# Gate products and query scaling in a two-layer graph network on one Trainium2 core: operands exchanged, work moved between engines

## The chip, the cores and the metric

The kernel runs on one core of a Trainium2 chip. The metric is the device time of one execution in microseconds (us); the time of a version is the median over its runs, lower is better. The engines are named as in the profile: PE (TensorE, with its weight loads as PEld), DVE (VectorE), ACT (ScalarE), POOL (GpSimd) and SP (SyncE, which here only issues transfers). PSUM is the memory into which PE writes, SBUF the one from which it reads.

## The reference

Rows `x` (4096 x 128) pass four residual layers, each on the normalised rows: a masked attention with cosine scores, thirty steps of a recurrence, a second masked attention, and a mixture of eight experts in which each row uses only one.

```python
x = x + _L0_gnn_ref(_layernorm(x), adj, Wq, Wk)
x = x + _L0_ffn_ref(_layernorm(x)[None], ...)[0]
x = x + _L1_gnn_ref(_layernorm(x), adj, ...)
x = x + _L1_ffn_ref(_layernorm(x)[None], ...)[0]

# _L1_gnn_ref: q, k, v are linear in the rows
scores = q @ k.T / sqrt(d);  scores = where(adj > 0, scores, neg)
att = softmax(scores) @ v;   return elu(att)

# _L1_ffn_ref
H = gelu(xf @ W1 + b1)                       # 512 hidden features
probs = softmax(H @ Wg + bg);  assign = argmax(probs)   # 8 experts
out = probs[assign] * (H @ Wd[assign] + bd[assign])     # per row
```

## The kernel before

The 4096 rows are 32 tiles of 128, taken four at a time as eight chunks of 512. `k.x` holds all rows in SBUF. The stages are separate blocks that run one after the other, each with its own programs for the engines, which meet only by semaphores and at the ends of the blocks: first normalisation, weights, attention a, recurrence, `normalise_b` (L1069), `scale_queries` (L1200), `row_maxima` (L1276), attention b, `choose_experts` (L1390), `run_experts` (L1656). Within a block the order of each engine is the order in which its program is written.

Matrices that need more than 16 bits are split: `hi` is the value in 16 bits and `lo` the rest, and a product is three products of 16-bit tiles. A product of float32 operands appears in the trace as two passes, each with its own weight load.

**Second normalisation.** Query times key is computed as (row times a combined matrix `m_aug`) times row, so the normalised rows themselves are the keys. Per chunk, DVE makes the normalised rows `f` (L187, four instructions) with the reciprocal roots that POOL computes just before (`invert_rows`, L174 to L179, three instructions per chunk); PE transposes them; ACT copies the transposed chunk to `f_t` and to `sta_hi` and casts the rows to `row_hi`; DVE subtracts for `sta_lo` and POOL for `row_lo` (L1138). PE then multiplies each of the four row tiles with both halves of `m_aug` (L1182, 16 passes of 128 columns, row by feature). One half gives the length of each query row (ACT squares with accumulation, L1157); the other, the query rows, is kept by DVE in `g_rows` (L1116). Eight products per chunk with a vector of ones (L1190) sum the rows, from which `v_mean` follows (L1127). `f` and `f_t` have two buffers each.

**Query scaling.** Only then the largest length is known: POOL reduces it over the partitions (L1213), ACT takes the root, DVE makes the scale, multiplies every chunk of `g_rows` (L1241), PE transposes it (L1269), ACT casts it to `mov_hi` (L1224) and DVE subtracts for `mov_lo` (L1246). `row_maxima` does work only if a flag, computed from the largest length, is set; the trace of this input shows none.

**Choosing experts.** Per chunk c, PE turns the normalised rows (L1429, four transposes), computes the 512 hidden features (L1439 to L1441, twelve products of 512 columns, four groups h), and for the gate multiplies each 128 x 128 piece of the hidden values, as loaded weight, with eight columns of the gate matrix (L1449, 16 products, 32 passes of 8 columns per chunk). DVE adds the bias, finds the expert and its one-hot row (`choose`, L1535 to L1551); PE counts ranks within the expert (`ranks`, L1461 and L1463, 14 small products); DVE makes the row addresses (`places`, L1557 to L1565) and the gate weight (`weigh`, L1570 to L1575) from an Exp that ACT computes (L1502). POOL copies `x` beside the normalised rows (L1636) and scatters the chunk to DRAM with four indirect transfers (L1643). ACT's other work is a cast per chunk (L1488) and four Gelu (L1495); Gelu and Exp alternate, each with an ACT_TABLE_LOAD.

The order on PE is `turn_rows(c+2)`, `hidden(c+1)`, `logits(c)`, `ranks(c-1)`; on DVE `choose(c)`, `places(c-1)`, `weigh(c-1)`, and for the last chunk places, `table()` (the list of tiles that the next stage reads), then weigh. POOL sends chunk c after `weigh(c)` and after copying x for chunk c+2. When all 32 transfers have landed, the block ends and SP begins to load the sorted tiles (L1684). `KEEP_WARM` products (L1480) run on PE after the last ranks.

## Time and profile before

| what | us |
|---|---|
| time, median of 3 runs | 1477.67 |
| lowest and highest of the runs | 1471.68, 1481.14 |
| the profiled execution: its time | 1479.26 |
| the profiled execution: its span, first to last instruction | 1477.3 |
| busy: PE, PEld, DVE, ACT, POOL | 1324.2, 847.8, 1260.7, 1107.4, 753.3 |

The busy times overlap, as the engines run beside each other. They are sums over all stages; which engine limits a stage is read from the stage. The times in the rows below are counted from the first instruction of the profiled execution.

### The profile page before, as it was taken

Reading aid. Unit: us, or ns where it says so; the run is one execution under the profiler, and the core shown is the slowest. Engines: PE = TensorE matmul, PEld = TensorE weight load, DVE = VectorE, ACT = ScalarE, POOL = GpSimd, SP = SyncE. Lnnn points to the kernel's source line nnn. Section 1 sums busy time; section 2 is a strip of 40 time slices with the busy share of each in tenths; the row PEclk is TensorE's granted clock in tenths of the full one; section 3 lists DMA queues with packets and bytes.
Section 4 is the critical chain, followed back from the end, with each engine's and each line's share of the span. In section 5 each row is a group of like instructions: output and inputs, shape, how many; then the busy total and the mean of one; then the engine's idle time right before and its main releaser. Section 6 shows DMA issues by size and latency. Waiting matters only on the chain. (4 is left out here: it accounts for less than half of the span.)

```text
span 1477.3 us, 28445 instructions
## 1 busy us (share of the span) xinstructions
PE 1324.2 (90%) x7975; PEld 847.8 (57%) x8035; DVE 1260.7 (85%) x2250; ACT 1107.4 (75%) x1784; POOL 753.3 (51%) x795
## 2 busy tenths in 40 slices
PE   5599999999968999999999965999999999599596
PEld 4444444444425888888888864444444444276374
DVE  6779999999989999999999974889999999644363
ACT  5477776777747999999999944887888887463572
POOL 4135455455445888888888861123333233226154
PEclk9799999999998999999999988999999999888897
DMA  6045555555509980000000020555555554002330
GB/s 254 1 162 187 192 199 175 195 193 187 188 28 326 335 267 0 0 0 0 0 0 0 0 114 0 199 186 193 194 196 186 186 196 170 0 33 79 99 90 21
DMA packets 64680, 185.95 MB, mean 126 GB/s; under 512 B 4190, under 2 KB 46434, under 8 KB 48116
## 3 DMA queue, kind: packets, MB, share of 16 engines
q1 hardware_dynamic: 61236, 178.40, 35.3%
q0 software_dynamic: 2816, 6.37, 1.2%
q8 instruction: 27, 0.44, 0.1%
q10 hardware_dynamic: 576, 0.53, 0.1%
q14 instruction: 25, 0.20, 0.0%
HBM read 144.71 MB, written 41.09 MB: 126 GB/s over the span
## 5 line engine op out<-in xcount | busy, mean ns | idle before, releaser
L926 PE MATMUL r_p_y<-w_ffn,r_z_t 128*128 128x128 f32 x1920 | 253.0, 275 | 4.9 <-DVE x_rows L1035 1.5
L926 PEld LDWEIGHTS r_p_y<-w_ffn,r_z_t 128*128 128x128 f32 x1920 | 253.0, 192 | 6.2
L565 POOL TENSOR_TENSOR b_lo<-b_prob,b_hi 128x1024 f16<-128x1024 f32 x32 | 79.9, 2498 | 256.9 <-ACT b_hi L536 256.9
L609 DVE SCALAR_TENSOR_TENSOR b_prob<-b_adj,b_prob 128x1024 f32<-128x1024 int32 x128 | 188.0, 1473 | 24.3 <-ACT b_prob L529 24.1
L1048 POOL TENSOR_TENSOR r_stat<-r_stat,r_minus_half 128x8 f32<-128x8 f32 x120 | 196.5, 1638 | 9.4
L609 DVE SCALAR_TENSOR_TENSOR a_prob<-a_adj,a_prob 128x1024 f32<-128x1024 int32 x128 | 182.0, 1422 | 20.2 <-ACT a_prob L529 20.2
L529 ACT ACTIVATE b_prob<-b_p_s,shift,g_unit 128x1024 f32<-128x1024 f32 x128 | 154.1, 1204 | 51.4 <-PE b_p_s L465 51.1
L529 ACT ACTIVATE a_prob<-a_p_s 128x1024 f32<-128x1024 f32 x128 | 131.1, 1024 | 73.7 <-PE a_p_s L465 73.7
L998 DVE BATCH_NORM_STATS2 r_parts<-r_z 128x6 f32<-128x256 f32 x480 | 181.0, 417 | 1.3 <-ACT r_z L950 1.3
L565 POOL TENSOR_TENSOR a_lo<-a_prob,a_hi 128x1024 f16<-128x1024 f32 x32 | 81.5, 2546 | 181.7 <-ACT a_hi L536 181.7
L991 DVE SCALAR_TENSOR_TENSOR r_h<-r_tanh,r_p_y 128x512 f32<-128x512 f32 x240 | 162.6, 677 | 1.6 <-ACT r_tanh L946 1.6
L946 ACT ACTIVATE r_tanh<-r_p_y 128x512 f32<-128x512 f32 x240 | 144.6, 603 | 18.5 <-PE r_p_y L904 18.5
L536 ACT CAST a_hi<-a_prob 128x1024 f16<-128x1024 f32 x128 | 133.0, 1039 | 27.5 <-DVE a_prob L609 26.1
L950 ACT ACTIVATE r_z<-r_h 128x512 f32<-128x512 f32 x240 | 151.2, 630 | 2.4 <-DVE r_h L991 2.4
L954 ACT COPY r_z_t<-r_p_t 128x512 f32<-128x512 f32 x240 | 140.6, 586 | 6.6 <-PE r_p_t L915 6.5
L915 PE MATMUL r_p_t<-early,r_z_unit 128*128 128x128 f32 x960 | 144.5, 273 | 0.0
L536 ACT CAST b_hi<-b_prob 128x1024 f16<-128x1024 f32 x128 | 132.7, 1036 | 14.8 <-DVE b_prob L609 14.0
L617 DVE TENSOR_TENSOR a_lo<-a_prob,a_hi 128x1024 f16<-128x1024 f32 x96 | 128.1, 1334 | 0.0
L617 DVE TENSOR_TENSOR b_lo<-b_prob,b_hi 128x1024 f16<-128x1024 f32 x96 | 116.5, 1214 | 0.8
L1006 DVE TENSOR_TENSOR r_z_unit<-r_z,r_stat 128x384 f32<-128x384 f32 x240 | 113.2, 472 | 2.2 <-POOL r_stat L1048 2.2
L915 PEld LDWEIGHTS r_p_t<-early,r_z_unit 128*128 128x128 f32 x960 | 113.8, 142 | 1.1 <-issue 1.1
L476 PE MATMUL a_p_o<-a_hi,row_hi 128*128 128x512 f16 x256 | 97.1, 379 | 15.0 <-DVE a_lo L617 14.3
(292 smaller groups left out, 3029.3 us busy)
## 6 DMA issues: line engine op xcount, KB each, us to landing
a_adj<-in_adj_t SPq DMA_DIRECT2D x64, 1024.0 KB, 4.8
b_adj<-in_adj_t SPq DMA_DIRECT2D x64, 1024.0 KB, 4.8
sorted_rows<-blank SPq DMA_DIRECT2D x7, 4160.0 KB, 32.7
e_got<-sorted_rows SPq DMA_DIRECT2D x36, 130.0 KB, 2.1
sorted_rows<-blank SPq DMA_DIRECT2D x1, 4290.0 KB, 34.5
x_rows<-in_x SPq DMA_DIRECT2D x4, 512.0 KB, 6.9
wd_raw<-in_wd SPq DMA_DIRECT2D x1, 2048.0 KB
late<-in_late SPq DMA_DIRECT2D x1, 756.0 KB
```

The source lines that it names most:

```text
L529: nc.scalar.activation(prob[st][:], p_s[st % 2][:], ACT.Exp, bias=0.0 if is_a else k.shift[:, 0:1], scale=1.0 / UNIT ** 2 if is_a else k.g ...
L536: nc.scalar.copy(hi[st][:], prob[st][:]).then_inc(s["hi_ready"], 1)
L565: nc.gpsimd.tensor_tensor(lo[POOL_STEP][:], prob[POOL_STEP][:], hi[POOL_STEP][:], ALU.subtract).then_inc(s["lo_pool_ready"], 1)
L609: nc.vector.scalar_tensor_tensor(prob[st][:], adj[transfer % ADJ][:, st % 2, :], 0.0, prob[st][:], ALU.is_gt, ALU.mult).then_inc(s["masked ...
L617: nc.vector.tensor_tensor(lo[st][:], prob[st][:], hi[st][:], ALU.subtract).then_inc(s["lo_ready"], 1)
L915: last = nc.tensor.transpose(p_t[g % TB][:, P * t:P * t + P], z_unit[g][:, D * t:D * t + D], k.ident[:])
L926: last = nc.tensor.matmul(out[:, D * t:D * t + D], z_t[g % R][:, P * t:P * t + P], k.w_ffn[:], start=False, stop=(t == TPC - 1), skip_grou ...
L946: nc.scalar.activation(tanh[g % R][:], p_y[g % YB][:], ACT.Tanh).then_inc(s["tanh_ready"], 1)
L950: nc.scalar.activation(z[g][:], h[g % R][:], ACT.Silu).then_inc(s["z_ready"], 1)
L991: nc.vector.scalar_tensor_tensor(h[g % R][:], tanh[g % R][:], 0.01, p_y[g % YB][:], ALU.mult, ALU.add)\
L998: last = nc.vector.bn_stats(parts[g // 2][:, TPC // 2 * (g % 2) + i, :], tiles(z[g])[:, 2 * i:2 * i + 2, :].rearrange("p t d -> p d t"))
L1048: nc.gpsimd.tensor_tensor(stat[m][:, 1, :], stat[m][:, 0, :], minus_half[:], ALU.pow)\
```

## The change

Weights: a copy of the gate matrix with each group of eight columns padded with zeros to 32 (`wg_wide`), and a matrix `fold` that sums four groups of 32 partitions, are made on DVE. Recurrence: POOL computes the roots of the first five chunks at its end, while DVE still measures the later ones.

Second normalisation: the queries come from one product per chunk whose loaded weight is the scaled matrix and whose moving operand is `f_t` (feature by row, 512 columns), so they need no transposition. The scale comes from a bound on the matrix alone, before the first chunk, instead of from the largest length after the last. DVE makes `row_lo` in POOL's place. The flag for `row_maxima` is computed from squares of the centred queries, summed by a product per chunk. `f` and `f_t` have three buffers, `p_ft` two. `scale_queries` and `g_rows` are gone.

Choosing experts: the gate product has `wg_wide` as loaded weight and the hidden values as moving operand (512 columns); each of the four groups h writes its own 32 partitions of `p_lt`. ACT copies the result to SBUF (`keep`), and four products with `fold` (`logit_rows`) sum the groups and bring it to rows. `ranks(c)` stands ahead of the last group of `hidden(c+2)`. DVE does choose, weigh and places of the same chunk in one turn. Instead of Exp, ACT computes Tanh of half the value, and DVE gets the exponential from it as 2/(1 - tanh) - 1. ACT copies x and the tags in POOL's place.

```diff
 # prepare_weights, DVE, ahead of the reduction over wd
+            nc.vector.memset(k.wg_wide[:], 0.0).then_inc(s["wide"], 1)
+            nc.vector.tensor_reduce(k.fold[:], k.ident.rearrange("p (h e) -> p e h", e=WIDE), AX.X, ALU.add)
+            dve.wait_ge(s["wide"], 1)
+            nc.vector.tensor_copy(k.wg_wide[:, :, 0:E], wg.rearrange("p (h e) -> p h e", e=E))
 # recurrence, POOL, at the end
+            for g in range(EARLY_ROOTS):
+                invert_rows(k, x_stats, pool, g)
 # normalise_b, DVE
+            rows(0)
+            dve.wait_ge(s["m_summed"], 1)
+            nc.vector.tensor_scalar(bound[:, 0:1], p_mean[:, 0:1], float(D + 1), 1e-30, ALU.mult, ALU.max)\
+                .then_inc(s["scaling"], 1)
+            rows(1)
+            dve.wait_ge(s["rooted"], 1)
...
+            nc.vector.tensor_scalar(m_scaled[:], k.m_aug[:, D:2 * D], k.g_scale[:, 0:1], None, ALU.mult)\
+                .then_inc(s["scaling"], 1)
+            rows(2)
...
+            for i in range(CHUNKS):
+                lows(i)
+                if i + RING < CHUNKS:
+                    rows(i + RING)
+                queries_low(i)
...
+            dve.wait_ge(s["tops_ready"], 1)
+            nc.vector.tensor_reduce(top[0:CHUNKS, 0:1], p_top[0:CHUNKS, :], AX.X, ALU.max).then_inc(s["scaling"], 1)
...
 # normalise_b, POOL
+            nc.gpsimd.tensor_copy(center[:], k.center[:]).then_inc(s["preset"], 1)
+            pool.wait_ge(s["scaling"], 1)
+            nc.gpsimd.tensor_tensor(bound[:, 1:2], bound[:, 0:1], k.minus_half[:, 0:1], ALU.pow).then_inc(s["rooted"], 1)
+            for g in range(EARLY_ROOTS, CHUNKS):
+                invert_rows(k, x_stats, pool, g)
 # normalise_b, ACT, per i (waits left out)
+                    nc.scalar.copy(f_t[i % RING][:], p_ft[i % 2][:]).then_inc(s["ft_copied"], 1)
+                    nc.scalar.copy(k.sta_hi[:, chunk(i)], p_ft[i % 2][:]).then_inc(s["sta_hi"], 1)
+                    nc.scalar.copy(k.row_hi[:, TPC * i:TPC * i + TPC, 0:D - 1], f[i % RING][:, :, 0:D - 1]).then_inc(s["rows_hi"], 1)
+                    nc.scalar.copy(k.mov_hi[:, chunk(i - 1)], p_q[(i - 1) % 2][:]).then_inc(s["mov_hi"], 1)
+                    nc.scalar.activation(square[i % 2][:], p_h[:], ACT.Square).then_inc(s["squared"], 1)
 # normalise_b, PE, per i: four transposes of chunk i, then
+                    nc.tensor.matmul(p_q[c % 2][:], m_scaled[:], f_t[c % RING][:], start=True, stop=True).then_inc(s["q_ready"], 1)
+                    tops(i - 3)
+                    nc.tensor.matmul(p_h[:], center[:], k.mov_hi[:, chunk(c)], start=True, stop=True).then_inc(s["centred"], 1)
...
 # choose_experts, PE
             def logits(c):
+
                 pe.wait_ge(s["gelu_ready"], HC * (c + 1))
                 if c > 0:
+                    pe.wait_ge(s["lt_kept"], c)
+                for h in range(HC):
+                    last = nc.tensor.matmul(p_lt[WIDE * h:WIDE * h + WIDE, :], k.wg_wide[:, h, :], hid[c % 2][:, h, :],
+                                            start=True, stop=True)
+                last.then_inc(s["lt_ready"], 1)
+
+            def logit_rows(c):
+
+                pe.wait_ge(s["lt_kept"], c + 1)
+                if c > 0:
                     pe.wait_ge(s["logits"], c)
+                    pe.wait_ge(s["taken"], c + 1)
                 for t in range(TPC):
-                    for h in range(HC):
-                        last = nc.tensor.matmul(p_l[:, t, :], hid[c % 2][:, h, P * t:P * t + P], k.wg[:, E * h:E * h + E],
-                                                start=(h == 0), stop=(h == HC - 1))
+                    last = nc.tensor.matmul(p_l[:, t, :], l_t[c % 2][:, P * t:P * t + P], k.fold[:, 0:E], start=True, stop=True)
                 last.then_inc(s["l_ready"], 1)
...
             for c in range(CHUNKS):
-                if c + 2 < CHUNKS:
-                    turn_rows(c + 2)
                 if c + 1 < CHUNKS:
                     hidden(c + 1)
+                else:
+                    ranks(c - 1)
                 logits(c)
-                if c > 0:
-                    ranks(c - 1)
+                if c + 3 < CHUNKS:
+                    turn_rows(c + 3)
+                logit_rows(c)
 # choose_experts, ACT
+            for c in range(CHUNKS + 1):
+                for h in range(HC):
+                    if c + 1 < CHUNKS:
+                        gelu(c + 1, h)
+                    if h == 1 and c > 0:
+                        half_tanh(c - 1)
+                if c < CHUNKS:
+                    keep(c)
+                if c + 3 < CHUNKS:
+                    front(c + 3)
                 if c + 2 < CHUNKS:
...
+                    copy_x(c + 2)
 # choose_experts, DVE
             for c in range(CHUNKS):
...
+                choose(c)
                 if c + 3 < CHUNKS:
+                    rows_low(c + 3)
+                weigh(c)
+                places(c)
+                if c + 6 < CHUNKS:
+                    rows(c + 6)
             table()
-            weigh(CHUNKS - 1)
```

## Rows read from the trace of the kernel before

**Rows 1.** Windows by stage: us, then busy PE, PEld, DVE, ACT, POOL; clock; DMA.

```profile
900.40:917.20 16.80, 6.43 (x32) 4.82 (x32) 8.58 (x19) 6.18 (x10) 0.38 (x1) 0.70 0.00 0
...
1282.00:1372.50 90.50, 79.06 (x536) 55.48 (x536) 40.89 (x191) 44.65 (x60) 36.04 (x40) 0.78 0.14 48
```

**Rows 2.** Timeline, DVE in `normalise_b`: start, length, engine, line, operation, idle before.

```profile
867.91 1.14 DVE L187 TENSOR_SCALAR n_f<-x_rows,x_stats,rstd 128x127 f32<-128x127 f32 x4 [1.46 <-POOL rstd L179]
...
880.26 1.16 DVE L187 TENSOR_SCALAR n_f<-x_rows,x_stats,rstd 128x127 f32 x4 [0.93 <-POOL rx_variance L177]
...
883.60 1.16 DVE L187 TENSOR_SCALAR n_f<-x_rows,x_stats,rstd 128x127 f32 x4 [0.93 <-POOL rx_variance L177]
...
900.04 0.29 DVE L1127 TENSOR_SCALAR v_mean<-n_p_mean 128x128 f32<-128x128 f32 x1 [0.58 <-PE n_p_mean L1197]
```

**Rows 3.** Timeline from `scale_queries` to the first product of attention b.

```profile
906.71 0.38 POOL L1213 PARTITION_ALL_REDUCE q_top<-g_length  x1 [10.98 <-issue]
...
916.49 0.69 DVE L1246 TENSOR_TENSOR mov_lo<-q_p_t,mov_hi 128x512 f16<-128x512 f32 x1 [0.17 <-ACT mov_hi L1224]
...
918.97 0.58 PE L463 MATMUL b_p_s<-mov_hi,sta_hi 128*128 128x512 f16 x1 [3.14 <-PEq L1283]
```

**Rows 4.** Timeline, PE through one chunk of `choose_experts`.

```profile
1316.83 0.64 PE L1429 MATMUL c_p_ft<-early,c_pack 128*128 128x128 f32 x4
...
1317.30 0.38 PE L1439 MATMUL c_p_h<-c_f_hi,w_hi 128*128 128x512 f16 x1
...
1319.89 3.63 PE L1449 MATMUL c_p_l<-late,c_hid 128*128 128x8 f32 x32
...
1323.38 0.19 PE L1461 MATMUL c_p_rank<-c_one_hot,before_row 128*128 128x8 bf16 x2
...
1323.74 0.64 PE L1429 MATMUL c_p_ft<-early,c_pack 128*128 128x128 f32 x4
```

**Rows 5.** Windows: two of `choose_experts` and one of the recurrence's start.

```profile
1299.00:1304.00 5.00, 5.00 (x15) 2.18 (x14) 2.85 (x12) 2.46 (x4) 0.00 (x0) 0.50 0.00 0
...
1317.00:1320.00 3.00, 3.00 (x18) 1.67 (x17) 2.69 (x16) 2.46 (x3) 1.08 (x2) 1.00 0.16 57
...
453.00:455.20 2.20, 2.08 (x2) 0.50 (x2) 2.20 (x7) 0.83 (x3) 1.79 (x3) 0.50 1.09 332
```

**Rows 6.** Timeline, first and last chunk of `choose_experts` and its end.

```profile
1298.89 0.19 DVE L1535 TENSOR_TENSOR c_logit<-c_p_l,late 128x32 f32<-128x32 f32 x1 [4.00 <-PE c_p_l L1449]
...
1352.99 0.19 DVE L1535 TENSOR_TENSOR c_logit<-c_p_l,late 128x32 f32<-128x32 f32 x1 [2.69 <-PE c_p_l L1449]
...
1353.22 0.19 DVE L1538 TENSOR_REDUCE c_red<-c_logit 128x4 f32<-128x32 f32 x1
...
1361.27 0.23 DVE L1575 TENSOR_SCALAR c_pack<-c_red,e_back 128x4 f32<-128x4 f32 x1
...
1366.10 0.96 POOL L1643 DMA_INDIRECT sorted_rows<-c_pack,c_to_row  x1 [0.30 <-issue]
...
1372.58 0.34 SPq L1684 DMA_DIRECT2D e_got<-sorted_rows  x1
```

**Rows 7.** Groups by shape, ACT: busy us, mean ns of one, idle before.

```profile
L1151 ACT COPY n_f_t<-n_p_ft 128x512 f32<-128x512 f32 x8 | 4.7, 586 | 17.1 <-PE n_p_ft L1173 17.0
```

**Rows 8.** Timeline, PE at the start of the recurrence.

```profile
455.52 2.08 PE L904 MATMUL r_p_y<-r_z_unit,early 128*128 128x512 f32 x2 [0.41 <-DVE r_z_unit L187]
```

**Rows 9.** Groups by shape in `choose_experts`.

```profile
L1643 POOL DMA_INDIRECT sorted_rows<-c_pack,c_to_row x32 | 31.2, 975 | 48.6 <-DVE c_pack L1575 41.3 <-issue 7.3
L1495 ACT ACTIVATE c_hid<-c_p_h,late,e_unit 128x512 f32<-128x512 f32 x32 | 23.0, 779 | 3.2 <-PE c_p_h L1441 3.0
...
L1495 ACT ACT_TABLE_LOAD x6 | 7.7, 1283 | 0.8 <-PE c_p_l L1449 0.7
```

**Rows 10.** Timeline, DVE in `prepare_weights`, a reduction and the last instruction.

```profile
62.11 0.67 DVE L759 TENSOR_REDUCE w_own<-late 128x1 f32<-128x512 f32 x1
...
73.91 0.06 DVE L815 MEMSET blank<- 128x1 f32 x1
```

More of the change, by code:

```diff
@@ L43 @@
 TPC = CHUNK // P
+WIDE = 32
 STEPS = T // 2
@@ L1118, in _, with rows @@
-            slots(dve, 2, slot)
-            dve.wait_ge(s["squared"], CHUNKS)
-            nc.vector.tensor_reduce(k.g_length[:, 0:1], length[:], AX.X, ALU.max)
+            def rows(i):
+                if i >= RING:
+                    dve.wait_ge(s["ft_ready"], i - RING + 1)
+                    dve.wait_ge(s["rows_lo"], i - RING + 1)
+                dve.wait_ge(x_stats["inverting"], 3 * i + 3)
+                for t in range(TPC):
+                    last = normalised(k, f[i % RING][:, t, 0:D - 1], i, t, D - 1)
+                last.then_inc(s["f_ready"], 1)
@@ new lines, in queries_low @@
+            def queries_low(i):
+                dve.wait_ge(s["mov_hi"], i + 1)
+                nc.vector.tensor_tensor(k.mov_lo[:, chunk(i)], p_q[i % 2][:], k.mov_hi[:, chunk(i)], ALU.subtract)\
+                    .then_inc(s["mov_lo"], 1)
+            for i in range(RING):
+                last = nc.vector.memset(f[i][:, :, D - 1:D], 1.0)
+            last.then_inc(s["preset"], 1)
+            rows(0)
+            dve.wait_ge(s["m_summed"], 1)
+            nc.vector.tensor_scalar(bound[:, 0:1], p_mean[:, 0:1], float(D + 1), 1e-30, ALU.mult, ALU.max)\
+                .then_inc(s["scaling"], 1)
@@ L1154, in slot @@
-                if has(i, 2):
-                    act.wait_ge(s["g_ready"], i - 1)
-                    for t in range(TPC):
-                        last = nc.scalar.activation(square[b][:, t, :], p_g[b][:, 0, t, :], ACT.Square,
-                                                    accum_out=length[:, ds(TPC * (i - 2) + t, 1)])
-                    last.then_inc(s["squared"], 1)
-            slots(act, 2, slot)
+                    if i >= RING:
+                        act.wait_ge(s["q_ready"], i - RING + 1)
+                        act.wait_ge(s["sta_lo"], i - RING + 1)
@@ L1165, in _, with tops @@
             pe.wait_ge(s["preset"], 2)
-            def slot(i, b):
-                if has(i, 0):
+            def tops(i):
+                pe.wait_ge(s["squared"], i + 1)
+                pe.wait_ge(s["preset"], 4)
+                last = nc.tensor.matmul(p_top[0:CHUNKS, :], band[:, CHUNKS - i:2 * CHUNKS - i], square[i % 2][:],
+                                        start=(i == 0), stop=(i == CHUNKS - 1))
+                if i == CHUNKS - 1:
+                    last.then_inc(s["tops_ready"], 1)
+                else:
+                    last.then_inc(s["top_step"], 1)
@@ L1275, in row_maxima @@
+            pe.wait_ge(s["scaling"], 7)
+            nc.tensor.matmul(p_sum[:], k.ones[0:CHUNKS, :], top[0:CHUNKS, 2:3], start=True, stop=True).then_inc(s["mean_ready"], 1)
 def row_maxima(k):
     nc = k.nc
-    LIFT = 384.0
+    LIFT = 768.0
     with ExitStack() as ctx:
@@ L1435, in hidden @@
                 for h in range(HC):
+                    if h == 3 and c > 1:
+                        ranks(c - 2)
                     if c > 0:
@@ L1504, in _ @@
+            nc.scalar.activation(half[:, 0, 0:1], k.ones[:, 0:1], ACT.Gelu)
+            copy_x(0)
             front(0)
             front(1)
-            gelus(0)
-            for c in range(CHUNKS):
-                if c + 2 < CHUNKS:
-                    front(c + 2)
-                if c + 1 < CHUNKS:
-                    gelus(c + 1)
-                if c > 0:
-                    exps(c - 1)
-            exps(CHUNKS - 1)
+            for h in range(HC):
+                gelu(0, h)
+            front(2)
@@ L1898, in build @@
             adj, adj_in = adjacency(k, "b_", span)
[L1899 to L1903 removed]
+            normalise_b(k, x_stats, adj, adj_in)
+            row_maxima(k)
             attention(k, "b_", adj, adj_in)
```

358 lines of the change are left out of this document (164 added, 194 removed).

## The prediction

> **What bounds the kernel now.** The page's chain of waits reaches back only into the last stage (the experts' products), which the change leaves alone, so I read the stages one by one: first the windows by stage, to see which engine fills each; then the timelines at the stages' ends, as the stages are separate blocks and each counts until its last instruction. Two stretches show room. Between the last chunk of the second normalisation and attention b, 16.80 us hold 6.43 us of PE and 0.38 of POOL, with no DMA: nothing there runs beside anything else. In the expert choice PE is busy 79.06 of 90.5 us while DVE, ACT and POOL stay under 45 [rows 1]: that stage is PE's. Attention and recurrence keep their code.
>
> **Second normalisation, the slots.** Today DVE starts the first rows 1.46 us late, because POOL only then computes the roots, and each later slot of 3.3 us (880.26 to 883.60) holds 0.93 of waiting for POOL; the last instruction ends at 900.33 [rows 2]. Afterwards the roots of chunks 0 to 4 are made in the recurrence's tail, where POOL has nothing else, and the other three run while DVE is on earlier chunks. DVE then bounds the stage alone: rows 8 x 1.16 = 9.3; both `lows` 8 x (0.60 + 0.69) = 10.3 (0.69 is the subtraction of 512 columns in [rows 3], and I take 0.60 where both operands lie in SBUF); `queries_low` 8 x 0.69 = 5.5; memsets and the four scaling operations about 1.0. That is 26.2, so from the block's start at 866.4 (867.91 less the wait) to 892.6. Behind it comes what nothing covers: the cast of the last queries, the square, `tops` and the reduction over 512 columns, then four small operations with their waits: 0.6 + 0.4 + 0.6 + 0.4 + 0.7 + 2.2 = 4.9. End 897.5, against 900.33: 2.8 sooner. The cover of the new scaling chain (ACT square, PE, DVE, POOL, DVE) is rows(0) to rows(2); without it, it would cost some 2 us once. The three new ring buffers remove DVE's wait for POOL's `row_lo`. Best case: the tail also hides behind DVE, end 894. Worst: PE and ACT in turn set the slot (transposes, `ft_copied`, query product, cast), some 4.2 us, end 906.
>
> **Scaling block.** From 900.33 to the last `mov_lo` at 916.49 + 0.69 = 917.18 is 16.85 us; POOL's reduction over partitions begins only at 906.71. All of that goes. What follows, 1.8 us to the first product at 918.97, stays [rows 3]. `row_maxima` remains skipped: the squares are of centred queries, which are no longer than the raw ones. Together 2.8 + 16.85 = **19.7 us** (11 to 23).
>
> **Expert choice, one chunk.** Today a chunk takes 6.9 us on PE when the clock is whole: transposes at 1316.83, hidden 1317.30 to 1319.89 (2.6), gate 3.63, ranks 0.4, the next transposes at 1323.74 [rows 4]. Not all chunks have that clock: 1299 to 1304 ran at 0.50 of it (1.2 GHz), 1317 to 1320 at 1.00 (2.4 GHz) [rows 5]. From the first logits at 1298.89 to the last at 1352.99 the mean is 7.73 per chunk; from the last logits to the end of the last send (1366.10 + 0.96) it is 14.1 [rows 6].
>
> The new chain per chunk is hidden (2.6, with ranks 0.4 inside), four gate products, ACT's `keep`, eight passes of `logit_rows`; transposes fall into the wait for `keep`. `keep` is a copy of 128 x 512, 0.59 [rows 7], with its two waits 0.85. A pass of `logit_rows` at 0.117 (128 loaded columns are what takes the time in today's 32 passes in 3.63) makes 0.95. The gate product is the open price. A float32 product of 512 columns is two passes; in the trace the pair took 2.08 us right after a stretch at 0.50 [rows 5, 8], with its passes 0.86 apart, so 0.43 each at the whole clock. Eight of them one after the other are 3.45, about as long as today's 3.63; four products beside each other on their own 32 columns are 0.9. No row of before shows a product on 32 columns alone. I take **2.15**, five passes: the passes of one product follow each other, as both use the same 32 columns, and the first pass of the next product can begin beside the second. Period 2.6 + 0.4 + 2.15 + 0.85 + 0.95 = 6.95.
>
> The Trainium skill, TensorE: Matmul & The Clock Gate (Why this matters for your kernels), says that products on different column groups run at once, with 2.38 times the speed for three of them with 512 columns. By it, if it holds for float32, the gate would take about 1.1 to 1.4 (an estimate from that page). Against the change speaks the Trainium skill, TensorEngine Tiling (Array Packing), Key Properties: changing the tiling mode drains TensorE, which it would do twice in each of the eight chunks; no row of before shows what that costs.
>
> DVE waited 4.00 us for the first logits, so the first gate passes begin near 1294.8 [rows 6]; hidden(1) before them is unchanged. First logits 1294.8 + 2.15 + 0.85 + 0.95 = 1298.75; logits of chunk 6 six periods later, 1340.45. Chunk 7 has no hidden in front, but ranks(6), which waits for choose(6): 1.45 + 0.1 + 0.4 + 2.15 + 0.85 + 0.95 = 5.9, so 1346.35; now it is 1352.99, **6.6** later.
>
> **Behind the last logits.** Today DVE does choose, places, the 4.2 us of `table()` and only then weigh, whose result is out at 1361.27 + 0.23, and the four sends follow. Afterwards: choose 1.45, weigh 1.3 (five dependent operations, small ones being some 0.22 apart [rows 6], and one in front of them), places 1.05, 0.5 to start, four sends of 0.975 with 0.30 between them [rows 6, 9], 5.1: 9.4 in place of 14.1, **4.7** less. `table()` then lies beside the sends (4.2 against 5.6). Together 6.6 + 4.7 = **11.3 us**.
>
> **What is hidden there.** Two table loads of 1.28 us for most chunks go [rows 9]; ACT keeps four Gelu (0.78), Tanh 0.3, `keep` 0.59, a cast 0.59 and the copy of x 0.83, 5.4 per chunk, under the period. POOL loses its copies; its four sends are 5.1 per chunk. DVE: choose 1.45, low half 0.69, weigh 1.3, places 1.05, rows 1.11, 5.6. Weigh waits for Tanh, which stands behind the second Gelu of the chunk after next; behind it in DVE's queue are places and rows(c+6), needed three periods later. `logit_rows(c+1)` waits for places(c) (`taken`): done some 5.3 after the logits, before the 6.95. If the period falls under 5.6, these become the limit.
>
> **Weights.** On DVE a memset and a copy of 128 columns and a reduction of 128 columns are added; DVE ends that block (its last instruction is at 73.91). The reduction of 512 columns there took 0.67 [rows 10]; three small operations and a wait make **+0.6** (0.3 to 1.2).
>
> **Sum.** The profiled execution took 1479.26, 1.6 above the median of 1477.67. 1479.26 - 19.7 - 11.3 + 0.6 = 1448.9; less the 1.6, 1447.3. I say 1448.
>
> **Rivals.**
> - *Gate passes one after the other* (3.45): period 8.25, first logits 1300.05, chunk 6 at 1349.55, chunk 7 at 1356.75, end 1366.15: only 0.9 is gained there. 1479.3 - 19.1 - 0.9 = 1459. For it: every product of the trace waits for the one before. Against it: other columns of the array.
> - *All four beside each other* (0.9): period 5.7, chunk 7 at about 1336; then the row of sends is next, the first at 1303.1 and 32 x 1.27 to 1343.7, or the end after chunk 7 at 1346. 20 gained: 1440. The skill's page on TensorE named above points here.
> - *The slots do not shorten*: the loop PE to ACT to PE to ACT to DVE sets 4.2 us, the block ends at 906, 11 instead of 19.7: 1457.
> - *Tanh needs another table than Gelu*: the loads stay at two per chunk (2 x 1.28), ACT has 8.0 per chunk, and the period follows: 1457. For it: Exp does so today. Against it: the recurrence alternates Tanh with another function and the page shows no loads among its costly groups.
> - *Slower: the clock stays at 1.2 GHz through the expert choice.* PE now stops in each chunk for `keep`, and a quarter of the array works in the gate passes. At half the clock hidden is 5.1, ranks 0.7, gate 4.3, `keep` 1.1, rows 1.4: 12.6 per chunk, last logits near 1388.7, end 1398: 31 lost, 1479.3 - 19.1 + 31 = 1491. It turns the sign from a period of about 11. For it: chunks at 0.50 today [rows 5]; against it: others run whole, and the wait is under a microsecond.
>
> **How the numbers follow.** Forecast 0.44, one after the other 0.22, beside each other 0.18, slots 0.07, Tanh 0.04, clock 0.05. A measurement of this kernel tells about 1%, 14.8 us, from no change, so faster means under 1463: the first three, and most of the next two. Some of the sequential case and of the clock's bounds (two or three cold chunks, 2 us each) lies above: same 0.08. Faster 0.87, same 0.08, slower 0.05. Range 1437 to 1462: from the side-by-side case with the best normalisation to the sequential one with a few cold chunks.
>
> **What would show it.** First rows near 866.5, slots near 3.15, the block's last DVE instruction near 897.5, the first product of attention b 1.5 to 2 us behind. In the expert choice: gate products 2.15 from first to last pass, logits 7 us apart, no table load among Gelu and Tanh, last send 9.4 behind the last logits, POOL free of copies. Wrong would be gate passes of 3.4 or under 1.2, a slot of 4 or more in which DVE waits for ACT, a clock of 0.50 in most chunks, or a DVE that is still behind when the last logits come.

## The result, and the profile after

| | us |
|---|---|
| before, median of 4 runs | 1477.72 (1471.68 to 1481.14) |
| after, median of 4 runs | 1436.36 (1435.10 to 1437.77) |
| ratio, with its 95% interval | 0.9715 (0.9674 to 0.9756) |
| forecast | 1448 (1437 to 1462) |

The change is faster, by 41 us where about 30 were forecast; the time lies just under the range. The profiled executions have spans of 1477.3 and 1435.9. Between the same marks of both:

| from | to | before | after | difference | forecast |
|---|---|---|---|---|---|
| start | first product of attention a | 74.3 | 76.4 | +2.2 | +0.6 |
| there | first DVE instruction of the second normalisation | 792.1 | 792.5 | +0.4 | 0 |
| there | first product of attention b | 52.6 | 31.6 | -21.0 | -19.7 |
| there | first transposes of the expert choice | 365.8 | 364.5 | -1.3 | 0 |
| there | first logits | 14.1 | 12.1 | -2.0 | -0.1 |
| there | last logits | 54.1 | 40.7 | -13.4 | -6.5 |
| there | end of the last send | 14.1 | 9.1 | -5.0 | -4.7 |
| there | end | 110.2 | 109.0 | -1.2 | 0 |

Of the +2.2 at the start 0.4 are the new weight operations; the rest lies ahead of them, and that mark fell anywhere from 72.7 to 76.4 in the other profiles of this study. Between these marks the forecast missed 11 us (30.4 against 41.4): 6.9 of them lie between the first and the last logits, 1.9 ahead of the first logits, 1.3 each in the second normalisation and in attention b, 1.2 in the last stage, less 2.0 in the first two rows.

The second normalisation after the change, DVE's timeline (start, length, engine, line, operation, idle before; answers to [rows 2]):

```profile
868.95 0.34 DVE L189 TENSOR_SCALAR n_f<-x_rows,x_stats,rstd 128x127 f32<-128x127 f32 x1
...
877.52 1.11 DVE L189 TENSOR_SCALAR n_f<-x_rows,x_stats,rstd 128x127 f32<-128x127 f32 x4
...
880.52 1.11 DVE L189 TENSOR_SCALAR n_f<-x_rows,x_stats,rstd 128x127 f32<-128x127 f32 x4
...
892.49 0.69 DVE L1138 TENSOR_TENSOR mov_lo<-n_p_q,mov_hi 128x512 f16<-128x512 f32 x1 [1.11 <-ACT mov_hi L1207]
...
896.53 0.68 DVE L1173 TENSOR_REDUCE n_top<-n_p_top 8x1 f32<-8x512 f32 x1 [1.16 <-PE n_p_top L1224]
...
898.35 0.16 DVE L1183 TENSOR_SCALAR wide_scores<-n_p_sum 128x1 int32<-128x1 f32 x1 [0.47 <-PE n_p_sum L1268]
```

The slot is 3.00 us (877.52 to 880.52, forecast 3.15), with no wait in it; the wait for POOL at the front is gone. Only near its end does DVE stand: 1.11 us for ACT's cast of chunk 6, and 1.16 for the squares behind the last chunk. That is the uncovered tail that the forecast counted. PE's timeline shows the first product of attention b 2.0 us behind DVE's last instruction; of the scaling block of [rows 3] nothing is left:

```profile
900.53 0.58 PE L465 MATMUL b_p_s<-mov_hi,sta_hi 128*128 128x512 f16 x1 [2.21 <-PEq L1279]
```

One chunk of the expert choice on PE after the change (timeline; answers to [rows 4]):

```profile
1276.93 0.38 PE L1444 MATMUL c_p_h<-c_f_hi,w_hi 128*128 128x512 f16 x1
...
1278.87 0.20 PE L1476 MATMUL c_p_small<-c_one_hot,before_row 128*128 128x8 bf16 x2
...
1279.66 0.38 PE L1446 MATMUL c_p_h<-c_f_hi,w_lo 128*128 128x512 f16 x1
1279.96 1.07 PE L1454 MATMUL c_p_lt<-c_hid,wg_wide 128*32 128x512 f32 x8
1280.96 0.66 PE L1432 MATMUL c_p_ft<-early,c_pack 128*128 128x128 f32 x4
1281.73 1.06 PE L1465 MATMUL c_p_small<-fold,c_l_t 128*128 128x8 f32 x8
1282.65 0.38 PE L1444 MATMUL c_p_h<-c_f_hi,w_hi 128*128 128x512 f16 x1
```

The period is 1282.65 - 1276.93 = 5.72 us, against 6.95 forecast. Term by term: hidden with ranks 3.03 (forecast 3.0), gate products 1.00 until the transposes begin (2.15), then 0.77 in which the transposes hide ACT's copy (0.85), rows products 0.92 (0.95). One term is wrong, the gate product. The view of the tile that it writes shows why (count: least, median and longest ns, first and last start):

```profile
L1454 PE MATMUL c_p_lt<-c_hid,wg_wide x64: 592/617/1063, 1273.8 to 1314.1; 128*32 128x512 f32 x64
```

Each pass lasts some 0.6 us, as long as the passes of e1 and e2 below (median 592 ns), of which eight take 3.6; here all eight fit into 1.07, so they lie beside each other. The windows from first to last logits but one (us, busy PE, PEld, DVE, ACT, POOL, clock, DMA), and the end of the stage on DVE, POOL and SP (answers to [rows 6]):

```profile
1277.10:1311.40 34.30, 32.40 (x268) 16.60 (x266) 24.09 (x115) 26.85 (x50) 19.96 (x21) 1.00 0.22 79
```

```profile
1277.12 0.19 DVE L1571 TENSOR_TENSOR c_logit<-c_p_small,late 128x32 f32<-128x32 f32 x1 [3.18 <-PE c_p_small L1465]
...
1317.79 0.19 DVE L1571 TENSOR_TENSOR c_logit<-c_p_small,late 128x32 f32<-128x32 f32 x1 [2.86 <-PE c_p_small L1465]
...
1325.90 0.96 POOL L1683 DMA_INDIRECT sorted_rows<-c_pack,c_to_row  x1 [0.30 <-issue]
...
1332.15 12.75 SPq L1720 DMA_DIRECT2D e_got<-sorted_rows  x12
```

The clock is whole (1.00, 2.4 GHz) over six chunks, and half only in the last, behind a wait of 1.41 us; in the profile of before the mean between first and last logits is 0.82. That is a second thing to explain.

### The profile page after: what moved, and what is told of

The parts are those of the page before. It is cut to its first block and busy times, and to the rows that moved or that the text cites. A ratio compares the mean times of both kernels' runs of the same rounds, so it can differ in the third digit from the quotient of the medians.

```text
span 1435.9 us, 27702 instructions
## 1 busy us (share of the span) xinstructions
PE 1301.5 (91%) x7722; PEld 809.9 (56%) x7782; DVE 1258.8 (88%) x2260; ACT 1093.5 (76%) x1741; POOL 738.1 (51%) x780
## 5 line engine op out<-in xcount | busy, mean ns | idle before, releaser
L611 DVE SCALAR_TENSOR_TENSOR b_prob<-b_adj,b_prob 128x1024 f32<-128x1024 int32 x128 | 188.2, 1474 | 24.4 <-ACT b_prob L531 24.1
L1004 DVE BATCH_NORM_STATS2 r_parts<-r_z 128x6 f32<-128x256 f32 x480 | 205.8, 520 | 1.3 <-ACT r_z L956 1.3
L997 DVE SCALAR_TENSOR_TENSOR r_h<-r_tanh,r_p_y 128x512 f32<-128x512 f32 x240 | 186.8, 778 | 1.6 <-ACT r_tanh L952 1.5
L921 PE MATMUL r_p_t<-early,r_z_unit 128*128 128x128 f32 x960 | 149.0, 278 | 0.0
L1012 DVE TENSOR_TENSOR r_z_unit<-r_z,r_stat 128x384 f32<-128x384 f32 x240 | 137.8, 575 | 2.2 <-POOL r_stat L1054 2.2
L921 PEld LDWEIGHTS r_p_t<-early,r_z_unit 128*128 128x128 f32 x960 | 105.0, 141 | 9.1 <-issue 1.3
```

Source lines behind the costliest of these rows:

```text
L611: nc.vector.scalar_tensor_tensor(prob[st][:], adj[transfer % ADJ][:, st % 2, :], 0.0, prob[st][:], ALU.is_gt, ALU.mult).then_inc(s["masked ...
L921: last = nc.tensor.transpose(p_t[g % TB][:, P * t:P * t + P], z_unit[g][:, D * t:D * t + D], k.ident[:])
L997: nc.vector.scalar_tensor_tensor(h[g % R][:], tanh[g % R][:], 0.01, p_y[g % YB][:], ALU.mult, ALU.add)\
L1004: last = nc.vector.bn_stats(parts[g // 2][:, TPC // 2 * (g % 2) + i, :], tiles(z[g])[:, 2 * i:2 * i + 2, :].rearrange("p t d -> p d t"))
```

## The experiments

The times are to be held against 1436.4 of the changed kernel, from the runs of the result, and 1474 to 1477 of before, which was timed again beside each experiment.

**The gate product: e1, e2, e3.** Theory A is that products on different groups of 32 columns run beside each other while the two passes of one follow each other.

```diff
 # e1: weight of 128 columns, the four add up in all partitions (wg_wide is filled to match, not shown)
-    last = nc.tensor.matmul(p_lt[WIDE * h:WIDE * h + WIDE, :], k.wg_wide[:, h, :], hid[c % 2][:, h, :], start=True, stop=True)
+    last = nc.tensor.matmul(p_lt[:], k.wg_wide[:, h, :], hid[c % 2][:, h, :], start=(h == 0), stop=(h == HC - 1))
 # e2 (G = 1), e3 (G = 2): group g = h % G (the copy and the rows products take 32 x G partitions, not shown)
+    last = nc.tensor.matmul(p_lt[WIDE * g:WIDE * g + WIDE, :], k.wg_wide[:, h, :], hid[c % 2][:, h, :], start=(h < G), stop=(h >= HC - G))
```

> The changed kernel, but the gate product has a weight of 128 columns (the four groups of 32, all others zero) and its four products add up in all 128 partitions: same passes (8 of 512 columns), same result and layout, no separate groups of columns. Theory A (products on different groups of 32 columns run beside each other; the two float32 passes of one product follow each other): the eight passes now follow each other, 8 x 0.43 = 3.45 us from first to last in place of 1.06, a period of 8.1 in place of 5.72, eight times 2.4 = 19 us more than the changed kernel: 1455 us. Rival B (float32 passes of 512 columns overlap whatever columns they use, or are shorter than the 0.43 that I took from the recurrence): 1.06 stays, 1436 us. My prediction's rule (first pass of the next beside the second of the last, five passes) can't hold here, since all use the same columns.

> The changed kernel, but all four gate products add up in the same 32 partitions, so on the same 32 columns; the copy and the rows products take 32 partitions in place of 128. Theory A (only different columns run beside each other): eight passes one after the other, 3.45 us, period 8.1, 1455 us. Rival C (a product with few loaded columns is short by itself): 1.06 us stays, 1436 us.

> The changed kernel, but the gate products use two groups of 32 columns in turn (pieces 0 and 2 add up in the first, 1 and 3 in the second). Theory A: two products at a time, four passes in a row, 4 x 0.43 + 0.15 = 1.9 us, period 6.5, eight times 0.8 = 6.5 us more than the changed kernel: 1443 us. If groups beside each other only hide the start of the next product (the rule of my prediction, five passes for four groups), two groups would give no less than 2.15: 1445 us or more, and four groups could not have given 1.06.

| | gate, first to last pass | time | ratio to before |
|---|---|---|---|
| four groups (the change) | 1.06 | 1436.4 | 0.9715 (0.9674 to 0.9756) |
| two groups (e3) | 1.91 | 1442.65 | 0.9789 (0.9773 to 0.9806) |
| one group (e2) | 3.62 | 1457.0 | 0.9880 (0.9863 to 0.9896) |
| 128 columns (e1) | 3.60 | 1456.0 | 0.9875 (0.9859 to 0.9892) |

A chunk on PE, in the timelines of e1, e2 and e3:

```profile
1289.27 0.38 PE L1447 MATMUL c_p_h<-c_f_hi,w_lo 128*128 128x512 f16 x1
1289.48 3.60 PE L1455 MATMUL c_p_lt<-c_hid,wg_wide 128*128 128x512 f32 x8
1292.91 0.60 PE L1433 MATMUL c_p_ft<-early,c_pack 128*128 128x128 f32 x4
```

```profile
1290.17 3.62 PE L1455 MATMUL c_p_lt<-c_hid,wg_wide 128*32 128x512 f32 x8
```

```profile
1291.62 0.38 PE L1446 MATMUL c_p_h<-c_f_hi,w_lo 128*128 128x512 f16 x1
1291.93 1.91 PE L1455 MATMUL c_p_lt<-c_hid,wg_wide 128*32 128x512 f32 x8
1293.77 0.65 PE L1432 MATMUL c_p_ft<-early,c_pack 128*128 128x128 f32 x4
```

Theory A holds in all three, and in the change itself: with 8, 4 and 2 passes in a row, 8, 4 and 2 times 0.43 and some 0.18 for the end of the last give 3.62, 1.90 and 1.04. Passes of float32 do not overlap by themselves (e1), and few columns alone buy nothing (e2 is as long as e1). Nor do the products of e1 and e2 follow each other only because they add up in one place: the passes of hidden use all columns, and they start 0.21 to 0.22 us apart within a group h (1277.15 and 1277.36 in the changed kernel) as well as from there to the next group (1277.58), which adds up in a tile of its own.

The changes of mode, between products on all columns and products on 32, can be seen as well. The gate begins 0.21 us behind the start of the last hidden pass where the weight has 128 columns (1289.27 to 1289.48), as passes of hidden do, and 0.31 behind it where it has 32 (1291.62 to 1291.93). The transposes behind the gate begin 3.43 us after its start in e1, which is eight times 0.43, and 1.84 in e3, where four times 0.43 is 1.72. So each change costs some 0.1 us. The Trainium skill, TensorEngine Tiling (Array Packing), Key Properties, says that changing the tiling mode drains TensorE. These 0.1 us agree with it, though no run separates the mode from the narrower weight. I had counted it against the change, and it is a tenth of a microsecond.

**The old gate back: e4.**

```diff
 # shortened
-    logits(c): four products by wg_wide;  keep(c) on ACT;  logit_rows(c)
+    logits(c): for t, for h: nc.tensor.matmul(p_l[:, t, :], hid[c % 2][:, h, P * t:P * t + P], k.wg[:, E * h:E * h + E], ...)
```

> The changed kernel with the gate product of before (32 passes of 8 columns with the hidden values as weight; no copy, no rows product); everything else of the change stays. Theory A: the period goes back to the 6.9 us of a chunk at the whole clock, 7 x 1.2 + 1 = 9 us more: 1446 us, and if the clock falls in some chunks as it did before (mean 7.73 per chunk), 7 x 2 + 1 = 15 us more: 1451 us. Theory D (much of the gain is DVE's and POOL's new order, not the gate): under 5 us more, 1441 us or less.

1447.3 us, ratio 0.9813 (0.9796 to 0.9830): the gate product with its rows is worth some 11 us of the 41. That is the expectation's first case, a whole clock. First to last logits take 49.7 us, and the clock does not fall before the last chunk, though PE does the same passes as before:

```profile
1290.00:1300.00 10.00, 10.00 (x90) 7.58 (x90) 5.83 (x27) 5.97 (x13) 6.35 (x7) 1.00 0.21 76
1300.00:1310.00 10.00, 10.00 (x98) 8.40 (x95) 5.92 (x29) 6.64 (x14) 5.25 (x6) 1.00 0.24 85
```

(Windows of e4, columns as above.) So of the 13.4 us gained between first and last logits 49.7 - 40.7 = 9.0 come from the gate, and 54.1 - 49.7 = 4.4 from the clock or the order.

**The table loads: e5, e12.**

```diff
-    nc.scalar.activation(half[:], shifted[c % 2][:], ACT.Tanh, scale=0.5)
+    nc.scalar.activation(half[:], shifted[c % 2][:], ACT.Exp)
```

> The changed kernel with Exp in place of Tanh (DVE gets the same weights from it in as many operations), so that Gelu and Exp alternate again and each needs its table. My prediction put the removed loads at nothing, hidden under PE's period; that was right while the period was 6.95. Theory E: at a period of 5.72 there is no room: ACT has about 5.0 us of work per chunk, two loads of 1.28 make 7.6, ACT becomes the bound, 7 x 1.9 = 13 us more than the changed kernel: 1449 us. Rival: they stay hidden, or the loads are not there, 1436 us.

> The changed kernel with both the gate product of before (e4) and Exp in place of Tanh (e5). Theory H: with the loads the clock falls again in some chunks, mean over 7.5 us per chunk; 1451 us or more against 1447 of e4. Rival (hidden): the period of e4 is 6.9 to 7.1, ACT's work with two loads and without the copy out of PSUM is about 7.0 per chunk, so it just fits, 1447 to 1449 us at a clock of 1.00.

e5: 1452.4 us, ratio 0.9834 (0.9816 to 0.9853), 16 us more than the changed kernel. e12, the same with the old gate: 1444.95, ratio 0.9832 (0.9767 to 0.9898); three of its four executions took 1444.0 to 1445.1, no more than e4, and one 1463.0. The loads are hidden under a period of 6.9 and cost some 2 us per chunk under one of 5.72. In e5 the timelines of ACT and PE show how:

```profile
1288.10 1.28 ACT L1525 ACT_TABLE_LOAD   x1
1289.39 0.23 ACT L1525 ACTIVATE c_half<-c_shifted 128x32 f32<-128x32 f32 x1
1289.64 1.28 ACT L1511 ACT_TABLE_LOAD   x1
1290.93 1.44 ACT L1511 ACTIVATE c_hid<-c_p_h,late,e_unit 128x512 f32<-128x512 f32 x2
1292.28 0.58 ACT L1518 COPY c_l_t<-c_p_lt 128x512 f32<-128x512 f32 x1
```

```profile
1288.82 1.06 PE L1454 MATMUL c_p_lt<-c_hid,wg_wide 128*32 128x512 f32 x8
1289.82 0.66 PE L1432 MATMUL c_p_ft<-early,c_pack 128*128 128x128 f32 x4
1292.91 1.06 PE L1465 MATMUL c_p_small<-fold,c_l_t 128*128 128x8 f32 x8 [2.43 <-ACT c_l_t L1518]
```

The gate is done by 1289.9, but its copy stands in ACT's queue behind two loads and two Gelu, and PE waits 2.43 us for it. The clock, too, is lower there, 0.89 between first and last logits against 0.94 in the changed kernel, and no run separates its part from the wait. With Exp kept, the new gate gains nothing over the old one: the executions of e5 took 1449.6 to 1453.9 us, three of e12's four some 7 less. A short product on PE was bought with a wait for ACT, and it is the Tanh that makes that wait short.

**POOL's copies: e6.**

```diff
-    nc.scalar.copy(pack[c][:, :, D:2 * D], k.x[:, TPC * c:TPC * c + TPC, :])      # ACT, copy_x(c + 2) behind front(c + 3)
+    nc.gpsimd.tensor_copy(pack[c][:, :, D:2 * D], k.x[:, TPC * c:TPC * c + TPC, :])  # POOL, copy_x(c + 2) ahead of send(c)
```

> The changed kernel with POOL copying x and the tags again, ahead of its sends. Theory E: POOL has four sends of 1.27 per chunk and about 0.8 of copies more, 5.9 per chunk against a period of 5.72: it falls behind by 0.2 per chunk and the last send ends some 1.5 to 4 us later: 1438 to 1440 us. Rival: hidden, 1436 us.

1435.3 us, ratio 0.9727 (0.9710 to 0.9744): no difference. The rival holds. POOL's four sends and the two copies recur every 5.73 us (1283.92, 1289.67, 1295.38 the first send of three chunks), so they just fit the period; the expectation had taken 0.8 for the copies, they add 0.7.

**The old normalisation back: e7.** The functions of before for the recurrence's end, the second normalisation, the scaling and `row_maxima`, in the changed kernel.

> The changed kernel with the second normalisation, the query scaling and the recurrence's end of before; the expert choice stays changed. From the traces the part from the block's start to the first product of attention b shrank by about 20.3 us; if nothing of that is given back or added later, 1456 to 1457 us. Rival: part of the gain belongs to attention b (which was 1.3 us shorter after the change) and comes with it: 1458 us; or the gain is lost again elsewhere: 1450 us or less.

1459.75 us, ratio 0.9887 (0.9869 to 0.9905), 23 us more than the changed kernel. From the block's first DVE instruction to attention b it has 53.4 us against 31.6; 1.9 more lie between the last send and the next stage's first products, on a wait for a DMA, and attention b takes 365.6, as in before (365.8), where the changed kernel has 364.5. So 21 to 22 us belong to this part, nothing of it is given back, and the rival's share of attention b, 1.1, comes with it.

**Chunk 7: e8.** PE waits 1.41 us for the one-hot rows of chunk 6 ahead of the last gate.

```diff
-                else:
-                    ranks(c - 1)
                 logits(c)
+                if c + 1 == CHUNKS:
+                    ranks(c - 1)
```

> The changed kernel with the ranks of chunk 6 behind the gate products of chunk 7 in place of ahead of them: PE does not stand 1.41 us for the one-hot rows before the last gate products. Theory: the last logits come 1.5 to 2 us sooner and the last send ends up to 2 us sooner, 1434.5 us. Rival: the last logits must wait for the places of chunk 6 anyway (same PSUM tile), or POOL's sends of chunk 6 end no sooner, under 0.5 us, 1436 us.

1436.2 us, ratio 0.9731 (0.9714 to 0.9748): the same time. In its trace the last logits come 39.3 us behind the first in place of 40.7, but the last send ends 48.9 behind the first logits in place of 49.7, as POOL is still sending chunk 6. And a new wait appears, the one the rival named:

```profile
1313.05 1.85 PE L1465 MATMUL c_p_small<-fold,c_l_t 128*128 128x8 f32 x8 [1.25 <-DVE c_taken L1596]
```

**The clock: e9, e10, e11, e13, e16.** Each tries one difference between before, where the clock fell in the expert choice, and e4, where it stayed whole until the last chunk.

```diff
 # e9 (before): ranks(c - 2) ahead of the last group of hidden(c), not behind logits;  e10 (e4): ranks(c - 1) back behind logits(c)
 # e11 (before): Tanh for Exp
 # e13 (before), e14 (after): at the end of attention b
+    for n in range(30):
+        nc.tensor.matmul(p_s[n % 2][:, 0:CHUNK], k.sta_hi[:, 0:P], k.mov_hi[:, 0:CHUNK], start=True, stop=True)
 # e16 (before): ahead of turn_rows(0)
+    for n in range(5):
+        nc.tensor.matmul(p_h[n % HC][:], k.w1_hi[:, 0:P], k.sta_hi[:, 0:CHUNK], start=True, stop=True)
```

> The kernel before, with one thing of the change: ranks stands inside hidden, ahead of its last group, in place of behind the gate products. In the trace of before, the chunks of the expert choice ran at a granted clock of 0.84 of the whole (mean 7.73 us per chunk against 6.9 at the whole clock); with the old gate in the changed kernel they ran at 1.00 although PE did the same products. Theory F (the order decides: gate, ranks and transposes, all small passes, stand in one row in before, and the clock falls behind them): the clock stays at 1.00 and the logits come 7 x 0.8 = 5 us sooner, some 5 us less than before. Rival G (the fall comes from somewhere else, such as how the stage starts): the clock stays near 0.84, no change.

> The changed kernel with the gate product of before and with ranks behind it again, as before (e4 with ranks moved back). Theory F: the clock falls in some chunks as it did before, mean over 7.5 us per chunk, some 4 to 5 us more than e4: 1452 us. Rival G: the clock stays at 1.00 as in e4, within 1 us of e4: 1447 us.

> The kernel before, with one thing of the change: Tanh in place of Exp (and the three small DVE operations that this takes), so that ACT loads no tables between the Gelu. Open is why the clock of PE fell in the expert choice of before (0.84 of the whole, 7.73 us per chunk in place of 6.9) and not in the changed kernel, with the new gate or with the old one. Theory H (the loads: they delay the Gelu, and with them what PE may start): the clock stays at 1.00, and the time falls by 7 x 0.8 = 5 us against before. Rival G (the clock depends on where the small passes fall, which is set by how the stage starts): still some chunks at 0.50, within 1 us or so of before, plus nothing from the loads, which are hidden under a period of 6.9.

> The kernel before with 30 more products of 512 columns (their results are not used) on PE at the end of attention b, where PE stands idle for some 9 us until the expert choice starts. In before and in two variants of it the clock rose 6.0 us after the stage's first PE work and fell within the first gate, 12 to 13 us after it; in the changed kernels it rose after 3.7 to 5.1 us and did not fall, also with the old gate. Theory J (where the small passes of the gate fall against the clock's own rhythm decides, and the stage's start sets that): with another start the clock stays at 1.00 or falls at other places; hidden(0) at the whole clock saves 2 us, and if the clock stays 5 to 6 us more: 1468 to 1470 against 1476. Rival K (the old order of the stage makes it fall whatever the start): the clock still falls to a mean near 0.84, 1474 to 1475.

> The kernel before with five unused products of 512 columns on PE at the very start of the expert choice, in the 2.4 us in which it waits for the first rows. In four kernels of the old stage the clock has the same pattern, offset by offset from the stage's first PE work: it rises after 6.0 us and falls within the first gate; products before the stage (e13) changed nothing. Theory J (the pattern counts from PE's start after its pause): PE's start comes some 2.3 us earlier against the first gate, the clock rises near 3.8 us after the first transposes, as in the changed kernel, and then the first gate is run at the whole clock: 2 us are saved at the start and up to 5 more if no later gate falls: 1469 to 1474 against 1476. Rival K (the fall comes with the old stage whatever the start): the rise moves, the first gate still takes 4.1 us or more, 1474 to 1477.

Ratios to before: e9 1.0023 (1.0011 to 1.0036), e11 1.0003 (0.9988 to 1.0017), e13 1.0007 (0.9993 to 1.0021), e16 1.0003 (0.9984 to 1.0021): none is faster, and e9 is slower by 0.1 to 0.4%. e10 is 1448.2 (0.9858, 0.9793 to 0.9924), within 1 us of e4, in its profile with the clock at 1.00 until the last chunk. So neither the order of ranks, nor the loads, nor work on PE ahead of the stage decides. (In e13 PE still pauses for 4.2 us ahead of the first transposes, 10.6 in before; in e16 it pauses for 8.3 us ahead of the five products and not behind them.) The gate products of before and of e13, in their timelines:

```profile
1294.69 4.16 PE L1449 MATMUL c_p_l<-late,c_hid 128*128 128x8 f32 x32
1304.58 3.85 PE L1449 MATMUL c_p_l<-late,c_hid 128*128 128x8 f32 x32
```

```profile
1293.54 4.15 PE L1452 MATMUL c_p_l<-late,c_hid 128*128 128x8 f32 x32
1303.43 3.84 PE L1452 MATMUL c_p_l<-late,c_hid 128*128 128x8 f32 x32
```

Counted from the stage's first transposes (1284.77 and 1283.60) these are the same offsets to 0.03 us, although e13 did 30 products more ahead of them: the first gate begins at the whole clock, the clock falls within it, and the next hidden runs at half (its passes start 0.43 us apart, those ahead of the gate 0.22). The profiled execution of e16 shows the other case, with the same program order behind its five products:

```profile
1294.79 3.72 PE L1449 MATMUL c_p_l<-late,c_hid 128*128 128x8 f32 x32
...
1303.02 3.63 PE L1449 MATMUL c_p_l<-late,c_hid 128*128 128x8 f32 x32
...
1309.92 3.63 PE L1449 MATMUL c_p_l<-late,c_hid 128*128 128x8 f32 x32
...
1316.82 3.63 PE L1449 MATMUL c_p_l<-late,c_hid 128*128 128x8 f32 x32
```

Here the clock was half for some 3 us behind the first gate and then stayed whole until the last chunk, 6.90 us per chunk, first to last logits in 48.2 us in place of 54.1, and that execution took 1471.2 us. The rise that theory J wanted sooner came 7.0 us behind the first transposes, later than in before. But the twelve executions of e16 spread from 1471.2 to 1480.7, as those of before do, and their median is no lower. So the old stage can run either way, by 6 us, and what chooses in a given execution stays open; the expectation that the start sets it is not borne out by the times. With the old gate the changed kernel, too, has longer executions: one of four took 1465.0 us in e10 and 1463.0 in e12, at a mean granted clock of 0.953 and 0.951 over the whole execution, where the other three of each have 0.960 to 0.966. No profile shows where it fell in them.

**A faster version? e14, e15.** e14 puts the 30 products into the changed kernel; e15 adds e8 and four unused products at each of three waits of the last chunk, so that its last passes run at the whole clock.

> The changed kernel with the same 30 products at the end of attention b. The clock of the changed kernel stays at 1.00 from chunk 0 on, so only the cold start remains to be gained: transposes and the first three passes, 1.5 to 2 us: 1434 to 1435 against 1436.4. If the start moves the gate passes to a bad place (theory J with the new gate), the clock falls and it is 1440 or more.

> The changed kernel with the 30 products, with ranks of chunk 6 behind the gate of chunk 7 (e8), and with four unused products at three places of the last chunk where PE waits, so that its last gate and rows products (1.94 and 1.88 us at half the clock) run at the whole clock. Each part is 1 to 2 us by the traces: 1432 to 1434. If POOL's queue of sends sets the end (e8 gained 0.9 us there), 1434 to 1435.

1436.7 (0.9743, 0.9730 to 0.9757) and 1435.6 (0.9735, 0.9721 to 0.9749): neither can be told from the changed kernel. In e15 the last logits come 38.5 us behind the first in place of 40.7, but the end of the last send follows only 1.0 sooner: behind the last logits the row of sends decides.

## Why the prediction was wrong

The step that failed is "I take 2.15, five passes". The first half of its reason held: two passes of one product share their columns and follow each other (0.43 each; e2 has eight in 3.62). The second half, that the next product can begin only beside the second pass of the one before it, did not: products on other columns start at once, so four groups need two passes, 1.06. The price of 2.15 was a middle between 0.9 and 3.45 for which no row spoke, and the rival beside it, priced at 1440 with a chance of 0.18, was the true one. For it spoke a measurement: the Trainium skill, TensorE: Matmul & The Clock Gate (Why this matters for your kernels), gives 2.38 times the speed for three column groups. The estimate from it, 1.1 to 1.4, was nearer than mine, and the trace agrees: 3.62 / 1.06 = 3.4 times for four. Against a middle that rests on nothing, a figure measured for the same packing should have had the larger chance.

That the time lies below the range, and not only below the forecast, has a second reason. The rivals were added up on the time of the profiled execution, without the 1.6 us that the sum takes off to come to the median, and this one with 20 us gained, where its own end (1346 for 1367.06) gives 21. Added up as the sum was, it comes to 1437.3, and with the best normalisation, which the lower end of the range took for granted, to some 1434.

What this term is worth: (2.15 - 1.00) in six periods is 6.9 of the 6.9 us by which first to last logits were missed. The other points there cancel: the last chunk took 6.38 where 5.9 was forecast, its gate 1.94 and its rows 1.88 at half the clock, and the remaining terms of the six periods were together 0.5 shorter.

Point by point:
- *Slots 3.15, tail 4.9, scaling block 16.85.* Right: 3.00 per slot, 21.0 us gained against 19.7; e7 puts 21 to 22 on it.
- *First logits.* They came 2.0 us sooner, where 0.1 was forecast. 1.1 of it lies ahead of the gate (8.8 us from the first transposes to it, 9.9 in before), where the clock rose 3.7 us behind the first transposes and 6.0 in before. The rest is the gate with its rows, 3.3 in place of 4.2; of what its price saved, 0.57 went into a wait for the copy.
- *Behind the last logits 9.4.* Right, 9.1.
- *Weights +0.6.* 0.4.
- *Removed loads and POOL's copies cost nothing.* Right at the period that I forecast, and shown by e12; at the true period the loads would have cost 16 us (e5). The term was right by the same error that made the gate wrong. The copies are free at either.
- *DVE and POOL as the next limit.* Near: in the chunks in which DVE also makes rows it is full, the next logits find it without idle time, and POOL's 5.06 us of sends per chunk decide the end once the last logits come sooner (e8, e15).
- *The clock.* The forecast took every chunk of the new stage at the whole clock and compared it with a mean of 7.73, so some 7 x 0.82 = 5.7 us of its gain were the clock's, which it did not say; e4 puts clock and order together at 4.4. That the clock stayed whole came true until the last chunk; why it fell before is open.
- *Changes of mode.* Some 0.1 us each.
- *The rival at half the clock.* Its own terms (first logits 1301.6, six periods of 12.6, a last chunk of 9.1) give last logits near 1386 and a time near 1489, not 1388.7 and 1491. Nothing hangs on it.
- *Not foreseen:* the stage's first transposes come 1.24 us behind its first DVE instruction, and came 2.36 behind it in before (next section).

## What to carry to other kernels

Where a product fills few columns of the array, put the pieces on different groups of 32 columns: the time is that of the passes in one group, here 1.06 us where the same eight passes on shared columns take 3.6, and the changes of mode cost a tenth each. Price a removed cost at the period that the change will have, not at today's: loads that were free under 6.9 us per chunk cost 2 us per chunk under 5.7. And where a change replaces a product by a product, a copy and a product, look at what stands ahead of the copy in its engine's queue; that decides whether it is a gain.

## What the runs showed of the hardware that was not expected

Gelu and Tanh need no table load between them: in the changed expert choice ACT loads one table, ahead of everything, where e5 loads 13 more, of 1.28 us, two for most chunks.

POOL's copies seem to slow DVE beside them. DVE's first two entries in the stage, in the timelines of before and after:

```profile
1282.41 0.63 DVE L1613 COPY c_taken<-region 128x8 f32<-128x8 f32 x1 [2.15 <-PEq L405]
1282.95 3.31 DVE L187 TENSOR_SCALAR c_pack<-x_rows,x_stats,rstd 128x128 f32<-128x128 f32 x10
```

```profile
1263.78 0.17 DVE L1654 COPY c_taken<-region 128x8 f32<-128x8 f32 x1 [2.15 <-PEq L407]
1263.86 2.14 DVE L189 TENSOR_SCALAR c_pack<-x_rows,x_stats,rstd 128x128 f32<-128x128 f32 x8
```

The same copy of 128 x 8 takes 0.63 and 0.17, the rows 0.33 and 0.27 each; in before POOL copies x at that time, from 1282.40 on. In e6, where POOL copies later, four rows instructions beside its third copy take 1.35 us, and the same four 1.11 in the changed kernel:

```profile
1268.31 0.61 POOL L1671 COPY c_pack<-x_rows 128x512 f32<-128x512 f32 x1
1268.41 1.35 DVE L189 TENSOR_SCALAR c_pack<-x_rows,x_stats,rstd 128x128 f32<-128x128 f32 x4
```

```profile
1272.83 1.11 DVE L189 TENSOR_SCALAR c_pack<-x_rows,x_stats,rstd 128x128 f32<-128x128 f32 x4
```

A subtraction that reads PSUM, beside the second copy of e6, takes its usual 0.69. With one pair of each this stays an observation.

The granted clock can fall while PE has no idle time: in before it is 0.82 on the mean between first and last logits with PE busy 54.07 of 54.10 us, in e16's execution 0.92 with the same program order there (windows of before and of e16, columns as above):

```profile
1298.90:1353.00 54.10, 54.07 (x408) 41.61 (x408) 25.69 (x125) 35.80 (x47) 24.32 (x27) 0.82 0.15 53
```

```profile
1298.50:1346.70 48.20, 48.17 (x408) 39.20 (x408) 25.78 (x124) 35.45 (x47) 24.33 (x27) 0.92 0.17 60
```
